# Edge counts as logarithms added to the attention scores, in a two-layer graph network with graph attention

### What does this kernel compute?

```python
# x: 3125 x 128, src/dst: 100000 edges, dst sorted
edge_index = stack([src, dst])
# _L0_gnn_ref, two steps with the same weights
ef = concat([h[src], h[dst]])
att = sigmoid(mlp2(ef, att_W1, att_b1, att_W2, att_b2))
aggregated = segment_sum(mlp2(ef, msg_W1, ...) * att, dst)
h = mlp2(concat([h, aggregated]), upd_W1, ...) + h + relu(mean(x) @ glb_W + glb_b)
x1 = layernorm(x + h)
# _L1_gnn_ref
q, k, v = x1 @ Wq + bq, x1 @ Wk + bk, x1 @ Wv + bv
s = sum(q[dst] * k[src]); e = exp(s - segment_max(s, dst)[dst])
agg = segment_sum(e / segment_sum(e, dst)[dst] * v[src], dst)
v_out = where(deg > 0, agg, v)
out = layernorm(x1 + relu(v_out @ Wl + bl))
```

### What does the change do?

The counts are turned into logarithms in the message passes: ScalarE writes Ln(2c + 1e-18) in place of a copy, and VectorE multiplies negative ones by 1e30 (`far_off`), so that absent edges lie far off. The attention stage subtracts the logarithm from the negated score in the instruction that takes the minimum; the mask on GpSimd and the multiplication on VectorE go. Blocks are loaded as 128 rows instead of 125. The sigmoid becomes an exponential on ScalarE, an addition and a reciprocal on VectorE (`weigh`), twice a group, and square roots become Exp(-0.5 Ln), so that ScalarE uses one function table.

```diff
-                sp.wait_ge(count_copied, group_tick(p, g) + 1)
+                sp.wait_ge(none_far, group_tick(p, g))
...
-                sp.dma_start(cnt[:, b % 2, :], C_rows[b * BLK:(b + 1) * BLK, :]).then_inc(cnt_ld[b % 2], 16)
+                sp.dma_start(logc[:, b % 2, :], L_rows[b * BLK:b * BLK + P, :]).then_inc(logc_ld[b % 2], 16)
...
-                    sp.wait_ge(s_mul, len(EXP_PARTS) * (b + 1))
+                    sp.wait_ge(s_min, 4 * (b + 1))
...
-                for c0, c1 in ((0, 2 * SC), (2 * SC, NC)):
-                    gp.tensor_scalar(mask[:, b % 2, c0:c1], cnt[:, b % 2, c0:c1], 0.0, BIG / 2,
-                                     ALU.is_equal, ALU.mult).then_inc(mask_done, 1)
...
+            nc.scalar.preload_act_table_set("natural_log_exp_and_others")
...
-                    nc.scalar.copy(csb[:, u, :], count_ps).then_inc(count_copied, 1)
+                    nc.scalar.activation(csb[:, u, :], count_ps, ACT.Ln, scale=2.0, bias=tiny_c[:, :]
+                                         ).then_inc(count_read, 1)
...
-                    nc.scalar.activation(relu[:, u, four, D], lg[:, u, four], ACT.Sigmoid, bias=attb[:, :]
-                                         ).then_inc(weighed[u][h], 1)
+                    nc.scalar.activation(ex[:, u, four], lg[:, u, four], ACT.Exp, scale=-1.0, bias=attb_neg[:, :]
+                                         ).then_inc(exped[u][h], 1)
...
+                def weigh(u, n, h):
+                    four = slice(4 * h, 4 * h + 4)
+                    v.wait_ge(exped[u][h], n)
+                    v_.tensor_scalar(ex1[:, u, four], ex[:, u, four], 1.0, None, ALU.add).then_inc(one_more[u][h], 1)
+                    v.wait_ge(one_more[u][h], n)
+                    v_.reciprocal(relu[:, u, four, D], ex1[:, u, four]).then_inc(weighed[u][h], 1)
...
-                def count_hot(g, u, n):
+                def count_hot(g, u, n, prev):
                     first = v.value_load(first_row[0:1, bass.ds(l * NG + g, 1)], min_val=0, max_val=TILES)
+                    weigh(u, n, 1)
+                    if prev:
+                        far_off(g - 1, 1 - u)
...
+                def far_off(g, u):
+                    v.wait_ge(count_read, group_tick(p, g) + 1)
+                    v_.scalar_tensor_tensor(out=csb[:, u, :], in0=csb[:, u, :], scalar=FAR, in1=csb[:, u, :],
+                                            op0=ALU.mult, op1=ALU.min).then_inc(none_far, 1)
...
                     if prev:
                         merge(window(v, g - 1), 1 - u, m)
+                    weigh(u, n, 0)
                     dot(u, n, 2)
...
-                                        in1=mask[:, b % 2, place].rearrange("p (a n) -> p a n", a=n), scale=1.0,
+                                        in1=logc[0:BLK, b % 2, place].rearrange("p (a n) -> p a n", a=n), scale=-1.0,
...
-            def multiply(b, k):
-                c0, c1 = EXP_PARTS[k]
-                v.wait_ge(s_exp, len(EXP_PARTS) * b + k + 1)
-                v.nop(nofuse=True)
-                piece = score[:, b % 2, c0:c1]
-                v_.tensor_tensor(piece, piece, cnt[:, b % 2, c0:c1], ALU.mult).then_inc(s_mul, 1)
...
-                pe.wait_ge(s_mul, len(EXP_PARTS) * b + sum(c1 < 500 * j + m * BLK for _, c1 in EXP_PARTS) + 1)
+                pe.wait_ge(s_exp, len(EXP_PARTS) * b + sum(c1 < 500 * j + m * BLK for _, c1 in EXP_PARTS) + 1)
```

More of the change, by code:

```diff
@@ L22 @@
 BIG = 3.0e38
+FAR, NONE = 1.0e30, 2.0 ** 100
+TINY = 1.0e-18
 EPS = 1e-5
@@ L50, in build @@
     len_tab = nc.dram_tensor("len_tab", (1, WINDOWS), F32, kind="Internal").ap()
-    C_tab = nc.dram_tensor("C_tab", (WINDOWS * P, LO), F32, kind="Internal").ap()
-    C_rows = C_tab.rearrange("(d h) n -> d (h n)", h=HI)
+    L_tab = nc.dram_tensor("L_tab", (WINDOWS * P, LO), F32, kind="Internal").ap()
+    L_rows = L_tab.rearrange("(d h) n -> d (h n)", h=HI)
     with ExitStack() as ctx:
@@ L76, in build @@
         centre = sb("centre", [P, P])
-        unused = sb("unused", [P, 1])
         eps_c = sb("eps_c", [P, 1])
+        tiny_c = sb("tiny_c", [P, 1])
         dst0 = sb("dst0", [P, TILES])
@@ L114, in build @@
         attb = sb("attb", [P, 1])
+        attb_neg = sb("attb_neg", [P, 1])
         msgW2 = sb("msgW2", [P, D])
@@ L142, in build @@
         lg = sb("lg", [P, 2, TG])
+        ex = sb("ex", [P, 2, TG])
+        ex1 = sb("ex1", [P, 2, TG])
         ssum = sb("ssum", [WIN, 2, D + 1])
@@ L173, in build @@
         at = 0
-        cnt = part(2 * NC)[0:BLK, :].rearrange("p (u n) -> p u n", u=2)
-        mask = part(NC).bitcast(BF16)[0:BLK, :].rearrange("p (u n) -> p u n", u=2)
+        logc = part(2 * NC).rearrange("p (u n) -> p u n", u=2)
         score = part(2 * NC)[0:BLK, :].rearrange("p (u n) -> p u n", u=2)
@@ L200, in build @@
         value = xT[0:BLK, 0:NB * (D + 1)].rearrange("p (b d) -> p b d", b=NB)
-        yvar, ystd, yinv = (sb(n, [BLK, NB]) for n in ("yvar", "ystd", "yinv"))
+        yvar, yinv = (sb(n, [BLK, NB]) for n in ("yvar", "yinv"))
         ysq = sb("ysq", [BLK, 4, D], BF16)
@@ L207, in build @@
         none = sb("none", [BLK, 2])
+        logvar = sb("logvar", [BLK, NB])
         den = sb("den", [BLK, 2])
@@ L246, in build @@
         gathered, picked, added = (sems(n, 2, PAIRS) for n in ("gathered", "picked", "added"))
-        dotted, weighed, relu_ready = (sems(n, 2, 2) for n in ("dotted", "weighed", "relu_ready"))
+        dotted, exped, one_more, weighed, relu_ready = (sems(n, 2, 2) for n in (
+            "dotted", "exped", "one_more", "weighed", "relu_ready"))
         oh_ready, summed, sum_out, scat_done, merged = (sems(n, 2) for n in (
@@ L250, in build @@
         key_ready, hot_ready, hot_used = sem("key_ready"), sems("hot_ready", 2), sems("hot_used", 2)
-        counted, count_copied, count_out = sem("counted"), sem("count_copied"), sems("count_out", 2)
+        counted, count_read, none_far, count_out = sem("counted"), sem("count_read"), sem("none_far"), sems("count_out", 2)
         u_lin, u_pre, u_relu, u_new, u_h = (sems(n, 2) for n in ("u_lin", "u_pre", "u_relu", "u_new", "u_h"))
-        n_y, n_rows, n_c, n_var, n_std, n_inv, n_x1, n_turned, n_back, n_q, n_qT, n_v, n_val = (sem(n) for n in (
-            "n_y", "n_rows", "n_c", "n_var", "n_std", "n_inv", "n_x1", "n_turned", "n_back", "n_q", "n_qT",
+        n_y, n_rows, n_c, n_var, n_log, n_inv, n_x1, n_turned, n_back, n_q, n_qT, n_v, n_val = (sem(n) for n in (
+            "n_y", "n_rows", "n_c", "n_var", "n_log", "n_inv", "n_x1", "n_turned", "n_back", "n_q", "n_qT",
             "n_v", "n_val"))
-        cnt_ld, mask_done = sems("cnt_ld", 2), sem("mask_done")
-        s_ps, s_min, s_row, s_bias, s_exp, s_mul = (sem(n) for n in (
-            "s_ps", "s_min", "s_row", "s_bias", "s_exp", "s_mul"))
+        logc_ld = sems("logc_ld", 2)
+        s_ps, s_min, s_row, s_bias, s_exp = (sem(n) for n in ("s_ps", "s_min", "s_row", "s_bias", "s_exp"))
         p_turned, p_back, p_sum = sem("p_turned"), sem("p_back"), sem("p_sum")
-        f_dve, f_done, f_std, f_inv, f_out = (sem(n) for n in ("f_dve", "f_done", "f_std", "f_inv", "f_out"))
+        f_dve, f_done, f_log, f_inv, f_out = (sem(n) for n in ("f_dve", "f_done", "f_log", "f_inv", "f_out"))
         out_sem = sem("out_sem")
@@ L369, in store_counts @@
             def store_counts(l, p, g, u):
-                sp.wait_ge(count_copied, group_tick(p, g) + 1)
+                sp.wait_ge(none_far, group_tick(p, g))
                 sp.nop(nofuse=True)
-                sp.dma_start(C_tab[bass.ds((l * NG + g) * P, P), :], csb[:, u, :]).then_inc(count_out[u], 16)
+                sp.dma_start(L_tab[bass.ds((l * NG + g) * P, P), :], csb[:, u, :]).then_inc(count_out[u], 16)
             def one_pass(l, p):
@@ L447, in _, with load_logs @@
                 sp.nop(nofuse=True)
-            def load_counts(b):
-                sp.dma_start(cnt[:, b % 2, :], C_rows[b * BLK:(b + 1) * BLK, :]).then_inc(cnt_ld[b % 2], 16)
-            load_counts(0)
-            load_counts(1)
+            def load_logs(b):
+                sp.dma_start(logc[:, b % 2, :], L_rows[b * BLK:b * BLK + P, :]).then_inc(logc_ld[b % 2], 16)
+            load_logs(0)
+            load_logs(1)
             def store_rows(f):
@@ L464, in _ @@
                 if b + 2 < NB:
-                    sp.wait_ge(s_mul, len(EXP_PARTS) * (b + 1))
+                    sp.wait_ge(s_min, 4 * (b + 1))
                     sp.nop(nofuse=True)
-                    load_counts(b + 2)
+                    load_logs(b + 2)
                 if b - 2 in FLUSH:
@@ L681, in _ @@
                 update(l)
-            nc.scalar.activation(unused[:, :], eps_c[:, :], ACT.Sqrt)
             for c, first, m in CHUNKS5:
@@ L689, in _ @@
             act.nop(nofuse=True)
-            nc.scalar.activation(ystd[:, :], yvar[:, :], ACT.Sqrt, scale=1.0 / D, bias=eps_c[0:BLK, :]).then_inc(n_std, 1)
```

(60 more changed lines are left out.)

### What does the profiler show before the change?

The page is one execution under the profiler, slowest core; times in us unless marked ns, Lnnn a source line. Parts: engine busy times, 40 slices in busy tenths (PEclk is TensorE's granted clock), DMA queues, the critical chain, the costliest instruction groups (busy, mean ns, idle before and its releaser), DMA issues.

```text
span 2905.4 us, 51480 instructions
## 1 busy us (share of the span) xinstructions
PE 1963.4 (68%) x9382; PEld 1205.6 (41%) x9382; DVE 2105.1 (72%) x7954; ACT 996.7 (34%) x2818; POOL 1899.8 (65%) x1661
## 2 busy tenths in 40 slices
PE   3566667676766767567667677676665777767666
PEld 1233344343334334234334343343433555555555
DVE  4677777777777776577777777777777556677776
ACT  1333333333333333333333333333333222333233
POOL 5477777777777775277777777777776334454443
PEclk8777777768677777887776777867778888888888
DMA  2455555555555553455555555555554111111120
GB/s 81 163 154 151 152 152 151 151 150 150 151 150 152 152 151 100 149 151 151 152 151 151 152 151 151 152 152 151 152 152 129 46 53 78 66 73 73 63 89 30
DMA packets 219102, 372.51 MB, mean 128 GB/s; under 512 B 71182, under 2 KB 139634, under 8 KB 215922
## 3 DMA queue, kind: packets, MB, share of 16 engines
q0 software_dynamic: 75264, 205.62, 25.5%
q1 hardware_dynamic: 143783, 166.23, 18.3%
HBM read 313.28 MB, written 58.39 MB: 128 GB/s over the span
## 4 chain that ended last, share of the span: by engine, by line
POOL 32%; issue 28%; DVE 14%; PE 12%; DMA 6%; ACT 4%; SPq 2%; DVEq 1%; POOLq 1%; ACTq 0%
POOL arena L553 32%; PE psum_main L1354 5%; DVE arena L1086 3%; DMA arena<-A_tab,idx_st 3%; DVE arena L1110 2%; DMA idx_st<-in_idx 2%; PE scat L1379 2%; DVE arena L907 2%; PE psum_main L1368 2%; ACT arena L713 1%; DVE kept L1101 1%; ACT arena L648 1%; DVE arena L947 1%; DVE junk L924 1%; DVE hot_d L946 1%
## 5 line engine op out<-in xcount | busy, mean ns | idle before, releaser
L553 POOL DMA_INDIRECT arena<-A_tab,idx_st x1568 | 1563.0, 997 | 553.5 <-issue 453.1
L1230 PE MATMUL scat<-arena,oh 128*42 128x129 f32 x3136 | 670.6, 389 | 73.7 <-ACT arena L648 72.5
L1219 PE MATMUL psum_main<-bwin,oht 126*128 126x256 bf16 x1568 | 320.3, 315 | 581.9 <-DVE arena L907 507.0
L907 DVE TENSOR_TENSOR arena<-arena,psum_main 128x512 f32<-128x512 f32 x784 | 534.9, 682 | 228.8 <-DMA arena<-A_tab,idx_st 228.4
L1230 PEld LDWEIGHTS scat<-arena,oh 128*42 128x42 f32 x3136 | 494.9, 172 | 236.6 <-issue 199.5
L648 ACT ACTIVATE arena<-arena 128x128 f32<-128x128 f32 x1568 | 500.8, 390 | 36.2
L589 POOL TENSOR_SCALAR arena<-arena 125x896 bf16<-125x896 f32 (+1 forms) x50 | 279.5, 5603 | 351.9 <-DMA arena<-C_tab 345.7
L643 ACT ACTIVATE arena<-lg,attb 128x4 f32<-128x4 f32 x392 | 117.9, 301 | 888.2 <-DVE junk L924 888.2
L1219 PEld LDWEIGHTS psum_main<-bwin,oht 126*128 126x128 bf16 x1568 | 111.0, 104 | 735.9 <-DVE arena L907 639.5
L947 DVE TENSOR_SCALAR arena<-iota_c,keys 128x392 bf16<-128x392 bf16 x1176 | 394.1, 335 | 0.0
L924 DVE SCALAR_TENSOR_TENSOR junk<-arena,psum_main 128x128 bf16<-128x128 f32 x1568 | 383.5, 281 | 6.9
(11 more groups left out here) (203 smaller groups left out, 1884.5 us busy)
## 6 DMA issues: line engine op xcount, KB each, us to landing
rel_row<-rel_tab SPq DMA_DIRECT2D x196, 252.0 KB
C_tab<-csb SPq DMA_DIRECT2D x196, 196.0 KB, 2.0
arena<-C_tab SPq DMA_DIRECT2D x25, 1531.2 KB
arena<-A_tab,idx_st POOLq DMA_INDIRECT x1568
bwin<-B_tab SPq DMA_DIRECT2D x588, 21.0 KB
B_tab<-arena SPq DMA_DIRECT2D x52, 192.0 KB, 1.9
A_tab<-arena SPq DMA_DIRECT2D x52, 128.0 KB, 1.7
idx_st<-in_idx SPq DMA_DIRECT2D x196, 4.0 KB
```

Source lines behind the costliest of these rows:

```text
L553: gp.indirect_dma_start(arow[:, u, t, :], None, A_tab, bass.IndirectOffsetOnAxis(ap=idx_st[:, u, t:t + 1], axis=0)).then_inc(gathered[u][t ...
L907: v_.tensor_tensor(pre[:, u, 2 * q:2 * q + 2, :], arow[:, u, 2 * q:2 * q + 2, :], bg[q], ALU.add).then_inc(added[u][q], 1)
L1219: ins = mm(bank[q][:, place:place + 2 * D], oht[:, u, t * P:(t + 1) * P], bwin[:, u, :], start=True, stop=True)
L1230: ins = mm(scat[u][0:WIN, 0:D + 1], oh[:, u, t, :], relu[:, u, t, :], start=(t == 0), stop=(t == TG - 1))
```

### How fast was the old version?

| | |
|---|---|
| median of 3 runs | 2901.27 us (2899.4 to 2901.62) |
| profiled execution | 2907.19 us, span 2905.4 us |
| PE, busy share of the span | 68% |
| DVE | 72% |
| ACT | 34% |
| POOL | 65% |
| mean granted TensorE clock | 0.774 |

### What did the forecast say?

It took VectorE's multiplication, stretched by masks, to bound the attention stage and GpSimd's gathers the message passes, with VectorE becoming their pace: 2901 - 165 - 10 + 65 = about 2790 us, 8 times in 10 between 2735 and 2845.

### Did it help?

The kernel now needs 4.7% less time.

The changed kernel takes 2764.64 us (median of 4 runs, 2760.0 to 2767.58) against 2901.44 us of the kernel before in the same session: a ratio of 0.9527, 95% interval 0.951 to 0.9544. The profiled execution has a span of 2765.7 us.

A forecast was written before the change was run, and what follows sets the result against it.

The forecast's parts named there:

- The attention stage: Attention blocks: without masks and multiplications TensorE runs without a gap, 16.0 us a block against 22.6, a gain of 165 us.
- a first block of 16.85 us: Attention stage before: 16.85 us between first turns of blocks 0 and 1, GpSimd resting, one multiplication still on the path.
- Ten microseconds for table loads and flushes: Dropped table loads and flush steps were to give about 10 us more, beside the attention stage's gain.
- The message passes: Gathers on GpSimd set the pace; VectorE's added work makes it the pace, costing 65 us over 196 groups with jitter.
- the room: Message passes: VectorE's wait for gathers, 1.1 us a group, taken as its room for 1.4 us of new work.

### Why was the prediction right in its total and wrong in some of its steps?

The prediction said 2790 us (2735 to 2845) and faster; 2764.64 us were measured.

**The attention stage: the kind right, the path half right, mis-sized.** It said that the stage waited for VectorE's multiplication, which GpSimd's masks stretched, and that TensorE would run without a gap once both were gone, 16.0 us a block, 165 us less. Measured were 14.7 us a block and 191 us less (576.0 to 384.7 us). The main cause of the gain is that the masks no longer hold up VectorE. With the multiplication put back alone the stage took 388.5 us, with the masks put back alone 385.5 us, and with both (and the loads of the rows asked for after the multiplication again) 521.3 us. The three multiplications took 8.75 us beside two mask instructions of 10.94 us together, and 3.8 us without them.

What the step had wrong is that the multiplication was the one thing waited for. In the kernel before TensorE waited 57.5 us for it, in 12 waits, and 81.9 us, in 12 others, for the row minimum, which was late because the masks had held a small step on the finished rows ahead of it (L1110 or L1101, up to 6.7 and 7.5 us in place of 0.29). The change took both away: for the row minimum TensorE now waits 1.5 us. With both kinds of work put back it waited 82.6 us for the multiplication and never for the row minimum, and this is why 55 of the 191 us did not come back.

The size was off because 16.0 us came from a first block of 16.85 us, in which TensorE's first turns took 1.17 us for four; in a block of the changed kernel, with a granted clock of 1.00 around it, four take 0.61 us. The clock is part of the gain. Its mean was 0.86 in the stage before and is 0.98 now, and TensorE is busy 355.4 us in place of 410.8 us with the same 2225 products. So of the 191 us about 55 are faster products and 136 less standing still. With both put back the clock was 0.84 in the stage.

The stretching itself: the first multiplication, which reads two tiles in SBUF, took 6.39 us and ended 0.5 us after the masks, while the row minimum, which reads one operand from PSUM, took its usual 1.09 us beside a running mask. The Trainium skill (SBUF — State Buffer, section "SBUF: two separate sides") says that VectorE and GpSimd share a pair of ports as an exclusive lock, and that a VectorE operation with two inputs in SBUF and a GpSimd operation that reads SBUF block each other for a whole instruction. The trace agrees for the longer of the two mask instructions (2240 columns, 7.8 us), and not for the whole of the shorter one (896 columns, 3.2 us). In the kernel before:

```profile
2283.57 11.05 POOL L589 TENSOR_SCALAR arena<-arena 125x896 bf16<-125x896 f32 x2 [0.51 <-DMA arena<-C_tab]
...
2285.38 0.68 DVE L1008 TENSOR_TENSOR arena<-hT,xT 128x500 f32<-128x500 f32 x1 [1.70 <-PE psum_main L1302]
...
2287.09 7.55 DVE L1008 TENSOR_TENSOR arena<-hT,xT 128x500 f32<-128x500 f32 x1
```

The same sum of two tiles took its usual 0.68 us in the middle of the shorter mask instruction and 7.55 us beside the longer one. Why the shorter one let it pass no run here shows.

**Ten microseconds for table loads and flushes: not seen as such.** ScalarE's table loads did fall from nine to two, at 1.28 us each, but what they were worth was not measured apart. What the change gained outside the blocks and the passes is 14.8 us between the last gather and the first scores. The masks of the first two blocks ran there: VectorE's seven sums took 13.1 us in place of 4.3 us, and TensorE waited 9.9 us for them in place of 3.0 us. That is 7 of the 14.8 us. Another 6 are TensorE's work itself, busy 62.3 us at a granted clock of 0.77 before and 56.2 us at 0.87 now. With masks put back this stretch took 92.0 us, and with the multiplication put back and no masks 80.0 us.

**The message passes: the size right, the step wrong.** It said that VectorE had 1.1 us of room a group, would get 1.4 us of work and would become the pace, 65 us in two passes. The passes did lose 65 us (71.4 in the second, less 6.2 in the first), but not so. If VectorE were the pace, both passes would have slowed; the first makes 155 gathers in 200 us as before (154), the second 144, with VectorE less busy in the second (162.6 us against 177.2). The step that failed is the room. VectorE waited not only for gathers (21.0 us in 19 groups) but also for the load of a register (22.5 us), together 2.3 us a group. The new work also cost more than the 1.4 us of the sum: 25.3 us of busy time by the three new lines in about 19 groups and 12.1 us of waits ahead of them, 2.0 us a group. It still went into the two old waits.

What cost 71 us is code. VectorE's loop got longer, and in the second pass it lay so that instructions were fetched again on each turn: 121 packets of the instruction queue in the pass, and one stop of about 3 us for every four groups. With 32 tiny instructions ahead of the second pass, which take 0.56 us and otherwise only move its code, the packets fell to 6, the pass made 155 gathers in 200 us and the kernel took 2687.92 us, 76.7 us less. The store of the logarithms waits for VectorE in the same queue as the next indices for the gathers, and GpSimd's waits for indices rose with the stops (38.8 us in 400 us, and none with the code moved).

By the Trainium skill (Runtime: NRT & Kernel Launch, section "Instruction fetch mechanics") most engines hold 32 KiB of instructions, refilled in blocks of 16 KiB or 256 instructions, and a branch to a block outside what is held stops the engine for a fetch. That agrees with the packets and with the cure by moving code; which boundary the loop crossed, and whether a shorter loop would be safe at any place, no run here shows. How much of the loss goes by way of the store was not tried either.

The total came out near by luck: 26 us more gained in the blocks than it said, 15 us gained ahead of them where 10 were expected elsewhere, and a loss in the passes of the right size for the wrong reason. Where the loop's code lay decided it: with the code moved, and every instruction of the changed kernel's passes still there, the kernel takes 2687.92 us, below the stated range.

### What carries over to other kernels?

When VectorE steps on tiles in SBUF can share their time with GpSimd work that reads SBUF, cost the two together: put back alone, each was worth 1 to 4 us here, and the pair 137 us. Look at all such steps and at the times at which they meet: a step of 0.29 us held for 6.7 us made TensorE wait 6.8 us, longer than a held multiplication did (4.5 us). Count as room every wait of an engine in its cycle, also "issue" waits for a register load, since independent instructions placed there cost nothing here. When a loop of the same code runs at two speeds in two places, look at the instruction queue's packets in each stretch before explaining it by work; moving the code by a few instructions is a cheap test, and here also a gain of 77 us.

### What did the runs show of the hardware that was not expected?

- A loop body on VectorE that runs at full speed in one place of the program fetches instructions on every turn in another: 121 against 6 packets, with one stop of about 3 us a turn.
- Three multiplications of 125 x 1000 and 125 x 1136 elements took 8.75 us beside one pair of mask instructions on GpSimd of 10.94 us, and 3.8 us without; the masks alone, busy 212.5 of 300 us, cost the stage 1 us where they met only row minima, which read PSUM.
- A sum of two tiles in SBUF took 7.55 us beside a mask instruction of 2240 columns and 0.68 us in the middle of one of 896 columns.
- After a gap of 4.5 us on TensorE four turns took 1.17 us instead of 0.61; with the gaps gone the granted clock of the stage went from 0.86 to 0.98, which is 55 us of TensorE's busy time.
- VectorE goes on with independent instructions while the register for a later one is loaded: a wait of 1.2 us a group (22.5 us in 19) fell to 0.1 us (2.1 in 19).
